# A Mamba-like layer with a quantized FFN on one core: the output bias moves from TensorE to GpSimd

## The chip, the cores and the metric
One core of one Trainium2 chip. The metric is the time of one execution on the device in microseconds; of several runs the median is given.

## The reference
The input x is (8, 1024, 512) f32. Each of 8 sequences goes through this, position by position where it says so:

```
x_proj, z = split(x @ W_in + b_in)            # 512 -> 2 x 1024
x_conv    = causal depthwise conv(x_proj, 4 taps) + conv_b
h_t       = tanh(x_conv_t @ A + h_{t-1})      # 16 states, 1024 steps one after the other
y_t       = h_t @ C^T + Dp * x_conv_t
a         = (sigmoid(z) * y) @ W_out + b_out  # 1024 -> 512
x1        = layernorm(x + a)
hn        = layernorm(x1) * gamma + beta
f         = silu(hn @ dequant(fc1_q) + fc1_bias)      # 512 -> 2048
x2        = x1 + 0.5 * (f @ dequant(fc2_q) + fc2_bias)  # 2048 -> 512
out       = layernorm(x2)
```

What the change is about is the one term `+ b_out`, a row of 512 numbers that is the same for every token.

## The kernel before
The 1024 positions are cut into 16 chunks of 64; with 8 sequences a chunk has 512 tokens (`TOK`), in TT = 4 tiles of 128. Weights stay in SBUF. Products of f32 data are made of f16 parts: a high part and a low part (what the high part leaves over), so that a product of the mixer is three matmuls (L1424, L1425, L1426 in `three`) and one of the FFN is two (fc1: L1546, L1547; fc2: L1556, L1557).

The kernel is a software pipeline written out by hand. First rounds fill it, then `rounds(body)` runs r = 2 to 15, and last rounds drain it. In round r four chunks are in work: `R.f` = r (input projection `x_proj`, convolution, scan), `R.m` = r-1 (gate projection `z_proj`, gating, output projection `out_proj`), `R.b` = r-2 (first residual and LayerNorm, then the FFN) and `R.d` = r-3 (second residual, last LayerNorm, store). A round begins with eight `x_proj` and the transposes (L1480, L1493), and goes on with 18 steps s. In step s TensorE makes the four fc1 groups of hidden tile s (s < 16) and the four fc2 groups of hidden tile s-2 (`LAG` = 2), with the products of `R.m` strewn in between. Every engine has its own instructions in a fixed order, and waits for others on semaphores that count; all that stands behind a waiting instruction on its engine waits too.

What each engine does in a step: ScalarE applies silu (L607, L608) and reads part of the fc2 groups out of PSUM, scaled, into `tmp` (L625). VectorE adds up fc1 groups (L1049) and most fc2 groups (L1069), does the convolution (L978, L983, L987) and makes the low part of the next chunk's x (`x_lo`, L931, in steps 14, 16 and 17: `X_LO`). GpSimd makes the low part of silu (`silu_lo`, L1321, in step s that of tile s-1, which fc2 reads in step s+1), of the gated y (`y_lo`, L1340), gates the first four tiles (L1336), adds `tmp` to `zT` (L1330) and takes the inverse square roots of the LayerNorms (L1310, L1315). SyncE's queue loads and stores; the load of x for the residual of `R.m` (L513) waits until the LayerNorm of `R.b` has left the tile `xr`.

The output projection of a chunk adds up in four PSUM banks, `acc_bank[t]`, one for each token tile, over k = 0 to 7. `out_bias` stands in it ahead of k = 1, in step 6 of a round: eight matmuls (L1630) of a row of ones times a row of the bias, in 32-row tiles of the array, one tile for each bank, high and low part of the bias. The rows are made once at the start by VectorE in `setup_bias` (L938 to L941) from `bout`, which is loaded into `f_ring`. `residual` (L1027) then reads the bank, scales it and adds `xr`, on VectorE, at the start of the next round.

Of the kernel before, what the change touches and what calls it, by code (L numbers as in the profile page):

```python
# [87 lines left out]
STEP_PREP = 14  # L88
STEP_PREP2 = 16
X_LO = {14: (0, 1), 16: (2,), 17: (3,)}  # L90

def chain_in_a(s):

# [86 lines left out]
def seq_block_kernel(nc, xT_d, x_d, win_d, wout_d, q1_d, q2_d, par_d, bout_d, b2_d, a_d, ct_d,  # L180
                     selu_d, selh_d, ident_d, out_d):
    ctx = ExitStack()
    with ctx:
        def sb(name, shape, dt):
            return ctx.enter_context(nc.sbuf_tensor(name, shape, dt))

        def sem(name):
            return ctx.enter_context(nc.semaphore(name))
# [11 lines left out]
        par = sb("par", [P, NPAR], F32)  # L200
        bz_half = par[:, COL_BIN + KE:COL_BIN + 2 * KE]
        dp_sc = par[:, COL_DP:COL_DP + KE]
        bias_hl = sb("bias_hl", [P, 2, D], F16)
        bias_one = sb("bias_one", [P, P], F16)
        b2_sc = sb("b2_sc", [P, KD], F32)
        neg_half = sb("neg_half", [P, 2, TT], F32)

# [55 lines left out]
        s_xhi = sem("xT_hi")  # L263
        s_xlo = sem("xT_lo")
        s_xres_in = sem("x_loaded")
        s_bias = sem("bias_rows_set")
        s_xp_ps = sem("xp_psum")
        s_xp = sem("xp_ready")
        s_conv = sem("conv_step")
# [50 lines left out]

        stage = [x1b[:, :, :].rearrange("p a b -> p (a b)"), ffn_tmp[:, :, :].rearrange("p a b -> p (a b)")]
        ct_raw = f_ring[0:3 * NS, 0:2, :, :].rearrange("p a b c -> p (a b c)").bitcast(F32)
        bout = f_ring[:, 2, :, :].rearrange("p a b -> p (a b)").bitcast(F32)
        xr_last = xT_ring[:, (LAST - 1) % 2, :, :, :].rearrange("p q k t -> p (q k t)").bitcast(F32)\
            .rearrange("p (a b) -> p a b", a=TT)
        xp_flat = xp[:, :, :, :].rearrange("p e b t -> p (e b t)")
# [115 lines left out]
        @block.sync  # L442
        def _(sp):
            def load_xT(c, half):
                if half == 0:
                    sp.wait_ge(s_U_ps, nth(c - 1, 1, 1))
                else:
                    sp.wait_ge(s_xhi, nth(c, 4, 2))
                    sp.wait_ge(s_xlo, nth(c, 4, 2))
                sp.dma_start(xT_raw, xT_d[c][:, 2 * half:2 * half + 2, :]).then_inc(s_xraw, 16)  # L450

            def load_piece(n):
                kind, k = PIECES[n]

                if n >= N_FLOAT + 2 + Q_POOL:
                    sp.wait_ge(s_wq_dve, n - 2 - N_FLOAT - Q_POOL + 1)
                elif n >= N_FLOAT + 2:
                    sp.wait_ge(s_wq, n - 2 - N_FLOAT + 1)
                elif n == 2:
                    sp.wait_ge(s_w0_lo, 2)  # L460
                elif n > 2:
                    sp.wait_ge(s_wconv, n - 2)
                dst = stage[n % 2]
                if n >= N_FLOAT:
                    dst = dst.bitcast(I32)
                src = stage_src(kind, k)
                if kind != "q1":
                    dst = dst.rearrange("p (a b) -> p a b", a=src.shape[1])
                sp.dma_start(dst, src).then_inc(s_stage[n % 2], 16)

            def load_first(c, half):
                k = slice(2 * half, 2 * half + 2)
                sp.dma_start(x_first[c][:, k, :], xT_d[c][:, k, :]).then_inc(s_xfirst[c][half], 16)

            def load_first_weights(half):
                w = slice(half * 2 * P, (half + 1) * 2 * P)
                sp.dma_start(w_first[half], win_d[:, :, w]).then_inc(s_w0[half], 16)

            load_first(0, 0)
            load_first_weights(0)  # L480
            sp.dma_start(par[:, :], par_d).then_inc(s_par, 16)
            load_first(0, 1)
            load_first_weights(1)
            load_piece(1)
            for half in range(2):
                load_first(1, half)
            for dst, src in ((a_sb[:, :, :], a_d), (selu[:, :], selu_d), (selh[:, :, :, :], selh_d),
                             (ct_raw, ct_d), (ident[:, :], ident_d), (bout, bout_d)):
                sp.dma_start(dst, src).then_inc(s_const, 16)
            sp.dma_start(b2_sc[:, :], b2_d[0:1, :].rearrange("o (k p) -> p (o k)", p=P),  # L490
                         allow_slow_non_contiguous=True).then_inc(s_const, 16)
            def store(c):
                sp.wait_ge(s_on, nth(c, 4, 4))
                sp.dma_start(out_d[c], x1b[:, :, :]).then_inc(s_out, 16)

            for n in range(2, 4):
                load_piece(n)
            sp.wait_ge(s_xlo, 4)
            sp.dma_start(xr[:, :, :], x_d[0]).then_inc(s_xres_in, 16)
            for n in range(4, len(PIECES)):  # L500
                load_piece(n)
            load_xT(2, 0)
            load_xT(2, 1)

            def body(R):
                if R.has_d:
                    store(R.d)
                if R.has_next:
                    load_xT(R.r + 1, 0)
                if R.has_m:  # L510
                    if ran(R.b):
                        sp.wait_ge(s_x1b, nth(R.b, 4, 4))
                    sp.dma_start(xr[:, :, :], x_d[R.m]).then_inc(s_xres_in, 16)  # L513
                if R.has_next:
                    load_xT(R.r + 1, 1)

            rounds(body)
            sp.wait_ge(s_z_ps, nth(LAST - 1, 8, 8))
            sp.wait_ge(s_xres_in, nth(LAST - 1, 16, 16))
            sp.dma_start(xr_last, x_d[LAST]).then_inc(s_xres_in, 16)  # L520
            store(LAST - 2)
            store(LAST - 1)
            for t in range(TT):
                sp.wait_ge(s_on, nth(LAST, 4, t + 1))
                sp.dma_start(out_d[LAST][:, t:t + 1, :], x1b[:, t:t + 1, :]).then_inc(s_out, 16)
            sp.wait_ge(s_out, 16 * (CHUNKS - 1 + TT))
# [370 lines left out]
        def _(dve):  # L897
# [33 lines left out]
                nc.vector.tensor_tensor(xT_ring[:, slot, 1, k, :], xT_raw[:, k % 2, :], xT_ring[:, slot, 0, k, :],  # L931
                                        ALU.subtract).then_inc(s_xlo, 1)

            def setup_bias():

                dve.wait_ge(s_pool0, 4)
                for t in range(TT):
                    nc.vector.memset(bias_one[32 * t:32 * t + 1, :], GATE_SCALE * W_SCALE).then_inc(s_bias, 1)  # L938
                nc.vector.tensor_copy(bias_hl[:, 0, :], bout).then_inc(s_bias, 1)
                dve.wait_ge(s_bias, TT + 1)  # L940
                nc.vector.tensor_tensor(bias_hl[:, 1, :], bout, bias_hl[:, 0, :],  # L941
                                        ALU.subtract).then_inc(s_bias, 1)

            def split_first(half):
                w = slice(half * 2 * P, (half + 1) * 2 * P)
                dve.wait_ge(s_w0[half], 16)
# [76 lines left out]
            def residual(c, t):  # L1023

                dve.wait_ge(s_o_ps, nth(c, 4, t + 1))
                dve.wait_ge(s_xres_in, nth(c, 16, 16))
                nc.vector.scalar_tensor_tensor(xr_of(c)[:, t, :], acc_bank[t][:, :], 1.0 / (GATE_SCALE * W_SCALE),  # L1027
                                               xr_of(c)[:, t, :], ALU.mult, ALU.add).then_inc(s_r, 1)

# [143 lines left out]
            def first_rounds():  # L1173
# [16 lines left out]
                keep_tail(0, 0)  # L1190
                keep_tail(0, 1)
                setup_ct()
                setup_bias()
                split_piece(5)
                for pair in range(3):
                    conv_pair(1, pair)
# [108 lines left out]

        @block.gpsimd
        def _(pool):
            def ln12_rstd(c):
                pool.wait_ge(s_ve[0], nth(c, 2, 2))
                nc.gpsimd.tensor_tensor(rstd[:, 0:2, :], veps[:, 0:2, :], neg_half[:, :, :], ALU.pow)\  # L1310
                    .then_inc(s_rs[0], 1)
# [37 lines left out]
            def body(R):  # L1349
# [4 lines left out]
                for s in range(STEPS):  # L1354
# [11 lines left out]
                        y_lo(R.m, (s - 1) // 2)  # L1366
                    if R.has_d and s == STEP_R2 + TT - 1:
                        ln3_rstd(R.d)

            nc.gpsimd.memset(neg_half[:, :, :], -0.5).then_inc(s_pool0, 1)  # L1370

            nc.gpsimd.memset(h3[:, :], 0.0).then_inc(s_pool0, 1)
            nc.gpsimd.memset(ct3[:, :], 0.0).then_inc(s_pool0, 1)
            nc.gpsimd.memset(bias_one[:, :], 0.0).then_inc(s_pool0, 1)
            pool.wait_ge(s_const, 16 * 7)
            pool.wait_ge(s_pool0, 4)
            for n in range(N_FLOAT, N_FLOAT + Q_POOL):
                ffn_weights(n)
            gate(0, 0, th_first[0])
# [2 lines left out]
                y_lo(0, e - 1)  # L1382
            for e in range(GATE_POOL - 1, KE):
                y_lo(0, e)
            rounds(body)

            def ln3_half_rstd(half):
# [5 lines left out]
            def last_rounds():  # L1393
                a = LAST - 1
                ln12_rstd(a)
                for g in range(TAIL):
                    if g == 12:
                        pool.wait_ge(s_x1b, nth(a, 4, 4))
# [22 lines left out]
        def _(pe):  # L1421
# [201 lines left out]
                nc.tensor.matmul(out[:, :], ct3[:, e * P:(e + 1) * P], h3[:, :],  # L1623
                                 start=True, stop=True).then_inc(s_c_ps, 1)

            def out_bias():
                for part in range(2):
                    for t in range(TT):
                        rows = slice(32 * t, 32 * t + 32)
                        nc.tensor.matmul(acc_bank[t][:, :], bias_one[rows, :], bias_hl[rows, part, :],  # L1630
                                         start=False, stop=False, tile_position=(32 * t, 0))

            def out_proj(c, k, t, before):
                if t == 0:
                    pe.wait_ge(*gated(s_yha, s_yhi, c, k))
                    pe.wait_ge(s_ylo, nth(c, 8, k + 1))
                if k == 0 and before:
                    pe.wait_ge(*before)
                if k == 1 and t == 0:
                    out_bias()  # L1640
                tok = slice(t * P, (t + 1) * P)
                mm = three(acc_bank[t][:, :], y_ring[:, k % 3, 0, tok], y_ring[:, k % 3, 1, tok],
                           wout[:, 0, k, :], wout[:, 1, k, :], k == 0, k == KE - 1)
# [73 lines left out]
            def first_rounds():  # L1717
# [23 lines left out]
                h_select(0)  # L1741
                z_proj_first(7)
                pe.wait_ge(s_ct, 2)
                pe.wait_ge(s_bias, TT + 2)
                for e in range(3):
                    ch_proj(0, e, work[CH_FIRST[e]], None)
                u_proj(1, work[2], None)
# [138 lines left out]
```

## Time and the profile before

| | |
|---|---|
| median of 3 runs | 2140.45 us (2139.52 to 2140.49) |
| the profiled execution | 2140.25 us, of which 2138.5 from first to last instruction |
| granted TensorE clock, mean | 0.995 |
| busy: TensorE, VectorE, ScalarE, GpSimd | 98%, 82%, 75%, 53% |
| L1630, the bias products | 128 matmuls, 379 ns each, 9.8 us busy in all, as they overlap |
| L1330, adds of one tile on GpSimd | 419, mean 1335 ns |
| GpSimd waiting for ScalarE's silu (L1321) | 465.9 us in 104 waits |

The busy share is that of one engine's instructions over the whole span. Matmuls are pipelined, so that one has a duration of some 380 ns where the next starts 216 ns later: the pace of TensorE is read from starts. PE is TensorE, PEld its weight loads, DVE VectorE, ACT ScalarE, POOL GpSimd, and SPq the queue of SyncE.

### The profile page before, as it was taken

How to read it: one execution, taken by the hardware profiler on the slowest of the kernel's cores; microseconds unless marked ns; L12 is line 12 of the kernel's file. 1: busy time of each engine (PE TensorE's matmuls, PEld its weight loads, DVE VectorE, ACT ScalarE, POOL GpSimd, SP SyncE). 2: the span in 40 equal slices, each digit the busy share in tenths (PEclk: the TensorE clock that was granted, in tenths of full speed). 3: DMA queues.
4: the chain of work that ended last, by engine and by line, in shares of the span. 5: the costliest groups of instructions: out<-in, count | busy, mean ns of one | idle time of the engine just before them, and what ended most of it. 6: DMA issues, size and time to landing. Idle time of an engine off the chain costs nothing.

```text
span 2138.5 us, 32353 instructions
## 1 busy us (share of the span) xinstructions
PE 2085.4 (98%) x10262; PEld 909.8 (43%) x10262; DVE 1763.1 (82%) x2808; ACT 1612.6 (75%) x3207; POOL 1124.8 (53%) x912
## 2 busy tenths in 40 slices
PE   8899999999999999999999999999999999999896
PEld 3344444444444444444444444444444444444332
DVE  8777887978878788887888879788787888876887
ACT  5777868787787877878778687877878778786576
POOL 0427366362754627556373663627546275563767
PEclk9999999999999999999999999999999999999999
DMA  6400001010000100001000010100001000010001
GB/s 217 148 11 13 28 21 40 1 50 11 30 31 1 50 11 30 30 21 41 1 31 30 20 40 1 51 11 29 31 1 50 11 30 30 21 40 1 21 1 40
DMA packets 15355, 68.19 MB, mean 32 GB/s; under 512 B 1952, under 2 KB 3616, under 8 KB 9936
## 3 DMA queue, kind: packets, MB, share of 16 engines
q1 hardware_dynamic: 15184, 66.10, 8.8%
q8 instruction: 83, 1.36, 0.3%
q14 instruction: 88, 0.72, 0.1%
HBM read 49.32 MB, written 16.78 MB: 31 GB/s over the span
## 4 chain that ended last, share of the span: by engine, by line
PE 78%; DVE 9%; issue 7%; ACT 2%; POOL 2%; DMA 1%; DVEq 0%; SPq 0%; ACTq 0%; POOLq 0%
PE work L1424 9%; PE work L1425 9%; PE work L1426 9%; PE work L1556 9%; PE work L1546 8%; PE work L1557 8%; PE work L1547 8%; PE acc L1424 4%; PE acc L1425 4%; PE acc L1426 4%; DVE ffn_tmp L1049 3%; PE acc L1480 1%; PE work L1575 1%; DVE zT L1069 1%; PE work L1493 1%
## 5 line engine op out<-in xcount | busy, mean ns | idle before, releaser
L1049 DVE SCALAR_TENSOR_TENSOR ffn_tmp<-work,par,ffn_tmp 128x512 f32<-128x512 f32 x768 | 573.5, 747 | 157.3 <-PE work L1547 126.4
L1330 POOL TENSOR_TENSOR zT<-zT,tmp 128x512 f32<-128x512 f32 x419 | 555.6, 1335 | 150.7 <-ACT tmp L625 147.3
L1321 POOL TENSOR_TENSOR f_ring<-ffn_tmp,f_ring 128x512 f16<-128x512 f32 x256 | 296.6, 1159 | 466.2 <-ACT f_ring L608 465.9
L1069 DVE SCALAR_TENSOR_TENSOR zT<-work,par,zT 128x512 f32<-128x512 f32 x541 | 401.5, 745 | 135.4 <-PE work L1557 134.6
L625 ACT ACTIVATE tmp<-work,par 128x512 f32<-128x512 f32 x419 | 286.0, 684 | 242.2 <-PE work L1557 239.0
L1556 PE MATMUL work<-f_ring,q 128*128 128x512 f16 x1024 | 390.2, 381 | 11.7 <-DVE zT L1069 2.3
L1557 PE MATMUL work<-f_ring,q 128*128 128x512 f16 x1024 | 388.6, 379 | 0.0
L1424 PE MATMUL work<-xT_ring,win 128*128 128x512 f16 x992 | 376.5, 380 | 2.9 <-issue 1.9
L1425 PE MATMUL work<-xT_ring,win 128*128 128x512 f16 x992 | 376.0, 379 | 0.0
L1426 PE MATMUL work<-xT_ring,win 128*128 128x512 f16 x992 | 376.0, 379 | 0.0
L1546 PE MATMUL work<-nT,q 128*128 128x512 f16 x960 | 365.3, 381 | 9.9 <-DVE ffn_tmp L1049 4.3
L1547 PE MATMUL work<-nT,q 128*128 128x512 f16 x960 | 364.3, 379 | 0.0
L652 ACT ACTIVATE h_sb<-h_sb,u_sb 128x1 f32<-128x1 f32 x1024 | 299.8, 293 | 27.8
L594 ACT ACTIVATE ffn_tmp<-work,par 128x512 f32<-128x512 f32 x256 | 198.0, 773 | 65.0 <-PE work L1547 63.7
L1340 POOL TENSOR_TENSOR y_ring<-gy,y_ring 128x512 f16<-128x512 f32 x128 | 148.5, 1160 | 184.9 <-DVE y_ring L1102 184.9
L1424 PE MATMUL acc<-wout,y_ring 128*128 128x512 f16 x512 | 194.8, 380 | 3.6 <-POOL y_ring L1340 3.4
L1425 PE MATMUL acc<-wout,y_ring 128*128 128x512 f16 x512 | 194.8, 380 | 0.0
L1426 PE MATMUL acc<-wout,y_ring 128*128 128x512 f16 x512 | 194.8, 380 | 0.0
L983 DVE SCALAR_TENSOR_TENSOR conv_acc<-xp,par,conv_acc 128x512 f32<-128x512 f32 x256 | 188.6, 780 | 0.0
L1556 PEld LDWEIGHTS work<-f_ring,q 128*128 128x128 f16 x1024 | 99.7, 97 | 205.6 <-DVE ffn_tmp L1049 41.6
L1546 PEld LDWEIGHTS work<-nT,q 128*128 128x128 f16 x960 | 93.8, 98 | 161.1 <-DVE gy L1088 15.1
L607 ACT ACTIVATE ffn_tmp<-ffn_tmp 128x512 f32<-128x512 f32 x256 | 159.3, 622 | 0.4 <-DVE ffn_tmp L1049 0.4
(138 smaller groups left out, 2715.4 us busy)
## 6 DMA issues: line engine op xcount, KB each, us to landing
xr<-x_dram SPq DMA_DIRECT2D x15, 1024.0 KB, 4.8
out_dram<-x1b SPq DMA_DIRECT2D x15, 1024.0 KB, 3.8
conv_acc<-xT_dram SPq DMA_DIRECT2D x28, 512.0 KB, 3.7
x1b<-q_dram SPq DMA_DIRECT2D x4, 1024.0 KB, 5.1
ffn_tmp<-q_dram SPq DMA_DIRECT2D x4, 1024.0 KB, 4.8
ffn_tmp<-win_dram SPq DMA_DIRECT2D x2, 1024.0 KB, 9.0
xr<-xT_dram SPq DMA_DIRECT2D x2, 512.0 KB, 5.1
x1b<-win_dram SPq DMA_DIRECT2D x2, 512.0 KB, 6.2
```

Of the source, the lines that this page charges most:

```text
L652: nc.scalar.activation(h_sb[:, t + 1:t + 2], h_sb[:, t:t + 1], ACT.Tanh, bias=u_sb[:, t:t + 1]).then_inc(s_h, 1)
L1049: nc.vector.scalar_tensor_tensor(fa[:, s % 2, :], bank(c, "fc1", (s, g))[:, :], col(COL_S1 + KD * s + g), fa[:, s % 2, :], ALU.mult, ALU.a ...
L1069: nc.vector.scalar_tensor_tensor(zT[:, m, :], src[:, :], scale, zT[:, m, :], ALU.mult, ALU.add).then_inc(s_zd, 1)
L1321: nc.gpsimd.tensor_tensor(f_ring[:, q, 1, :], fs[:, s % 2, :], f_ring[:, q, 0, :], ALU.subtract).then_inc(s_flo, 1)
L1330: nc.gpsimd.tensor_tensor(zT[:, m, :], zT[:, m, :], tmp[:, m - 2, :], ALU.add).then_inc(s_zp, 1)
L1424: nc.tensor.matmul(out, lhs_hi, rhs_hi, start=start, stop=False)
L1425: nc.tensor.matmul(out, lhs_hi, rhs_lo, start=False, stop=False)
L1426: return nc.tensor.matmul(out, lhs_lo, rhs_hi, start=False, stop=stop)
L1546: nc.tensor.matmul(out, w, nT_of(c)[:, 0, g, :], start=True, stop=False)
L1547: nc.tensor.matmul(out, w, nT_of(c)[:, 1, g, :], start=False, stop=True).then_inc(s_p1, 1)
L1556: nc.tensor.matmul(out, w, f_ring[:, q, 0, :], start=True, stop=False)
L1557: nc.tensor.matmul(out, w, f_ring[:, q, 1, :], start=False, stop=True).then_inc(s_p2, 1)
```

## The change
`out_bias` and `setup_bias` go, with their tiles, their memset and the wait on `s_bias`. The bias, now a tile of its own and 128 rows of the same 512 numbers, is added by GpSimd to the residual input: `x_bias(c, t)` adds `bout` to token tile t of x, in place, and `residual` waits for `s_xb`, which counts these additions, where it waited for the load. In a round GpSimd does t = 0, 1 at the end of step 13 and t = 2, 3 at the end of step 15. For chunk 0 the four stand between `y_lo` in the first rounds, for the last chunk behind `ln12_rstd` at the start of the last rounds.

```
+X_BIAS = {13: (0, 1), 15: (2, 3)}
...
-        bias_hl = sb("bias_hl", [P, 2, D], F16)
-        bias_one = sb("bias_one", [P, P], F16)
+        bout = sb("bout", [P, D], F32)
...
-        bout = f_ring[:, 2, :, :].rearrange("p a b -> p (a b)").bitcast(F32)
...
-            def setup_bias():
-
-                dve.wait_ge(s_pool0, 4)
-                for t in range(TT):
-                    nc.vector.memset(bias_one[32 * t:32 * t + 1, :], GATE_SCALE * W_SCALE).then_inc(s_bias, 1)
-                nc.vector.tensor_copy(bias_hl[:, 0, :], bout).then_inc(s_bias, 1)
-                dve.wait_ge(s_bias, TT + 1)
-                nc.vector.tensor_tensor(bias_hl[:, 1, :], bout, bias_hl[:, 0, :],
-                                        ALU.subtract).then_inc(s_bias, 1)
...
             def residual(c, t):
 
                 dve.wait_ge(s_o_ps, nth(c, 4, t + 1))
-                dve.wait_ge(s_xres_in, nth(c, 16, 16))
+                dve.wait_ge(s_xb, nth(c, 4, t + 1))
...
         def _(pool):
+            def x_bias(c, t):
+                pool.wait_ge(s_xres_in, nth(c, 16, 16))
+                x = xr_of(c)[:, t, :]
+                nc.gpsimd.tensor_tensor(x, x, bout[:, :], ALU.add).then_inc(s_xb, 1)
+
...
                     if R.has_d and s == STEP_R2 + TT - 1:
                         ln3_rstd(R.d)
+                    if R.has_m:
+                        for t in X_BIAS.get(s, ()):
+                            x_bias(R.m, t)
...
-            nc.gpsimd.memset(bias_one[:, :], 0.0).then_inc(s_pool0, 1)
...
             for e in range(GATE_POOL - 1, KE):
                 y_lo(0, e)
+                if e < GATE_POOL - 1 + TT:
+                    x_bias(0, e - GATE_POOL + 1)
...
                 ln12_rstd(a)
+                for t in range(TT):
+                    x_bias(LAST, t)
...
-                if k == 1 and t == 0:
-                    out_bias()
...
-                pe.wait_ge(s_bias, TT + 2)
```

## Rows read from the trace of the kernel before

**Rows 1.** The page: busy us (share of the span) and instructions.
```profile
PE 2085.4 (98%) x10262; PEld 909.8 (43%) x10262; DVE 1763.1 (82%) x2808; ACT 1612.6 (75%) x3207; POOL 1124.8 (53%) x912
```
**Rows 2.** The chain that ended last, its longest pieces: start us, us, what.
```profile
112.49 1.88 issue
...
258.64 1.90 PE acc L1480 x16
...
1817.07 1.90 PE acc L1480 x16
```
**Rows 3.** Timeline around the bias products: start us, us, engine, line.
```profile
1079.40 0.38 PE L1623 MATMUL work<-h,ct 128*128 128x512 f16 x1
...
1079.71 0.61 PE L1630 MATMUL acc<-bias_hl,bias_one 32*128 32x512 f16 x8
...
1080.26 0.39 PE L1424 MATMUL acc<-wout,y_ring 128*128 128x512 f16 x1
```
**Rows 4.** Timeline of GpSimd in one round; in brackets idle time and its releaser.
```profile
1054.46 1.16 POOL L1321 TENSOR_TENSOR f_ring<-ffn_tmp,f_ring 128x512 f16<-128x512 f32 x1 [23.93 <-ACT f_ring L608]
...
1128.42 2.50 POOL L1330 TENSOR_TENSOR zT<-zT,tmp 128x512 f32<-128x512 f32 x2
...
1132.00 2.66 POOL L1330 TENSOR_TENSOR zT<-zT,tmp 128x512 f32<-128x512 f32 x2
...
1145.76 1.27 POOL L1330 TENSOR_TENSOR zT<-zT,tmp 128x512 f32<-128x512 f32 x1 [0.72 <-ACT tmp L625]
1146.99 1.16 POOL L1321 TENSOR_TENSOR f_ring<-ffn_tmp,f_ring 128x512 f16<-128x512 f32 x1
```
**Rows 5.** Timeline of TensorE in steps 15 and 17 of that round.
```profile
1139.35 0.38 PE L1556 MATMUL work<-f_ring,q 128*128 128x512 f16 x1
...
1148.89 0.38 PE L1426 MATMUL acc<-wout,y_ring 128*128 128x512 f16 x1
1149.11 0.38 PE L1556 MATMUL work<-f_ring,q 128*128 128x512 f16 x1
```
**Rows 6.** Timeline of VectorE in step 16 of that round.
```profile
1148.90 0.68 DVE L931 TENSOR_TENSOR xT_ring<-conv_acc,xT_ring 128x512 f16<-128x512 f32 x1
```
**Rows 7.** Timeline of step 4 of that round, GpSimd and VectorE.
```profile
1072.72 3.33 POOL L1330 TENSOR_TENSOR zT<-zT,tmp 128x512 f32<-128x512 f32 x2 [0.55 <-ACT tmp L625]
...
1073.82 1.10 DVE L987 SCALAR_TENSOR_TENSOR xp<-xp,par,conv_acc 128x512 f32<-128x512 f32 x1
...
1074.84 1.23 DVE L1020 SCALAR_TENSOR_TENSOR nmr<-mv,rstd 128x4 f32<-128x4 f32 x1
```
**Rows 8.** Timeline of the first rounds, GpSimd and TensorE.
```profile
85.73 1.15 POOL L1340 TENSOR_TENSOR y_ring<-gy,y_ring 128x512 f16<-128x512 f32 x1
...
87.13 0.38 PE L1424 MATMUL acc<-wout,y_ring 128*128 128x512 f16 x1 [2.46 <-POOL y_ring L1340]
...
91.40 0.38 PE L1623 MATMUL work<-h,ct 128*128 128x512 f16 x1
...
96.14 0.38 PE L1424 MATMUL acc<-wout,y_ring 128*128 128x512 f16 x1 [0.91 <-POOL y_ring L1340]
```
**Rows 9.** Windows: stretch, its length, busy of PE, PEld, DVE, ACT, POOL, PEclk, DMA.
```profile
88.00:91.00 3.00, 3.00 (x9) 1.08 (x8) 0.00 (x0) 1.85 (x6) 2.28 (x2) 0.50 0.23 96
112.00:114.00 2.00, 0.49 (x3) 0.00 (x0) 2.00 (x2) 1.80 (x7) 0.00 (x0) 1.00 0.00 0
```
**Rows 10.** Timeline of the first rounds, VectorE, and TensorE's wait for it.
```profile
49.60 0.90 DVE L938 MEMSET bias_one<- 1x128 f16 x4
...
51.61 1.22 DVE L924 TENSOR_SCALAR wout<-ffn_tmp 128x2048 f16<-128x2048 f32 x1
...
77.21 0.19 PE L1599 MATMUL work<-h_hi,selh 128*48 128x64 f16 x1 [1.51 <-DVE h_lo L1078]
```
**Rows 11.** The load of x in that round: first and last start, then landing.
```profile
L513 SPq DMA_DIRECT2D xr<-x_dram x1: 328/328/328, 1121.6 to 1121.6; - x1
...
DMA to landing us min/median/max: 4.9/4.9/4.9
```

More of the change, by code:

```diff
@@ L265, in seq_block_kernel @@
         s_xres_in = sem("x_loaded")
-        s_bias = sem("bias_rows_set")
+        s_xb = sem("x_plus_bias")
         s_xp_ps = sem("xp_psum")
@@ L487, in _ @@
             for dst, src in ((a_sb[:, :, :], a_d), (selu[:, :], selu_d), (selh[:, :, :, :], selh_d),
-                             (ct_raw, ct_d), (ident[:, :], ident_d), (bout, bout_d)):
+                             (ct_raw, ct_d), (ident[:, :], ident_d), (bout[:, :], bout_d)):
                 sp.dma_start(dst, src).then_inc(s_const, 16)
@@ L1192, in first_rounds @@
                 setup_ct()
-                setup_bias()
                 split_piece(5)
@@ L1373, in _ @@
             nc.gpsimd.memset(ct3[:, :], 0.0).then_inc(s_pool0, 1)
-            nc.gpsimd.memset(bias_one[:, :], 0.0).then_inc(s_pool0, 1)
             pool.wait_ge(s_const, 16 * 7)
-            pool.wait_ge(s_pool0, 4)
+            pool.wait_ge(s_pool0, 3)
             for n in range(N_FLOAT, N_FLOAT + Q_POOL):
@@ L1624, in ch_proj @@
                                  start=True, stop=True).then_inc(s_c_ps, 1)
[L1626 to L1631, printed above, removed]
             def out_proj(c, k, t, before):
```

## Prediction
> **What bounds the kernel now.** I read the busy shares first: TensorE is busy 98% of the span, VectorE 82%, ScalarE 75%, GpSimd 53% [rows 1]. Next the chain of work that ended last, where one pattern of work returns with a fixed period: the transposes at L1480 start at 258.64 us in round 3 and at 1817.07 in round 15, which is 12 periods of 129.87 us [rows 2]. So the 14 rounds (`rounds`, r = 2 to 15) are alike, and what is read in one of them counts 14 times. Then the timeline of one round, TensorE's matmul starts: nearly all follow each other some 0.216 us apart, as 1148.89 and 1149.11 do [rows 5], and what is left of idle time, 2% by the shares, is 2.6 us of a period in pieces of tenths. In the rounds TensorE sets the end. A microsecond taken from its queue is a microsecond gained, and one that it waits is lost, unless the engines behind it were late already. They were not late where it matters: in step 15 GpSimd waits for ScalarE, which waits for TensorE (0.72 us of idle time at 1145.76 [rows 4]).
>
> **What the change takes from TensorE.** The eight 32-row products of L1630 stand between the matmul of L1623 at 1079.40 and the L1424 at 1080.26 [rows 3]: 0.86 us from start to start where two neighbours elsewhere need 0.216. So the group costs 0.645 us, not eight times 0.38, since its products overlap (0.61 us for all eight). In chunk 0 the group stands ahead of a wait for GpSimd (0.91 us idle at 96.14 [rows 8]), which covers it: nothing gained. In the 14 rounds and the last rounds TensorE is dense around it: 15 x 0.645 = -9.7 us.
>
> **What it takes from VectorE.** `setup_bias` runs from 49.60 to 51.61 [rows 10], 2.0 us, in a stretch in which VectorE is never idle up to `h_parts`, and TensorE waits for that at 77.21 for 1.51 us [rows 10]. I take the smaller, -1.5 us (from 0 to -2.0). GpSimd's memset at the very start is covered, since GpSimd then waits for the weights to land.
>
> **What it adds to GpSimd.** Each `x_bias` adds two 128x512 f32 tiles of SBUF into one, like the adds of L1330. One of these starts at 1145.76 and the instruction behind it, with no idle time between, at 1146.99 [rows 4]: 1.23 us. Of 64 additions each group of four has its own place:
>
> Chunk 0: four adds between `y_lo` in the first rounds, where GpSimd waits for VectorE before most of them. They may hold up VectorE's gate products: +0.5 (0 to 2.5). Last chunk: four adds, 4.9 us, after `ln12_rstd`, where GpSimd then sits idle for over 20 us in a normal round (23.93 us before 1054.46 [rows 4]): 0 (up to +1, if the LayerNorm shift is held up).
>
> Step 13 (t = 0, 1): the adds start when the two of L1330 from 1132.00 end, at 1134.6, and end at 1137.1. The `silu_lo` of step 14 then starts at 1137.1 at the latest and ends at 1138.3 (1.16 us, as the one at 1146.99); TensorE reads it at 1139.35 [rows 4, 5]. Covered by about 1 us: 0. If that cover were gone, it would cost what it overruns by.
>
> Step 15 (t = 2, 3): this is the place. After the add of L1330 at 1145.76 comes `silu_lo` of step 16 at 1146.99, with no idle time before it, ending at 1148.15. TensorE reads its result (fc2, k = 15) at 1149.11, with a matmul of L1426 at 1148.89 just ahead and no gap [rows 4, 5]. Now two adds stand ahead of it. Queued behind the waiting matmul are the last half of the output projection, the rest of fc2 and the next round's `x_proj`, that is, everything. Also VectorE's `x_lo` (L931) of step 16 begins at 1148.90, inside the second add (1148.22 to 1149.45) [rows 6]. It has two inputs in SBUF, as the add has. What such a pair does is seen at 1072.7: two adds of L1330 took 3.33 us where the pair at 1128.42 took 2.50 [rows 4], and the L987 and the L1020 of VectorE that fell on them took 1.10 us and, for only 4 elements a row, 1.23 us [rows 7]. VectorE waits for the end of the running add, gets its turn, and GpSimd's next instruction waits for it. So `silu_lo` also waits for L931, 0.68 us long, of which I count 0.66.
>
> Sum for one round: 1148.15 + 2.46 + 0.66 = 1151.27 for the end of `silu_lo`. From a GpSimd result to the matmul that waited for it took 0.25 us (86.88 to 87.13 [rows 8]), which gives 1151.52 against 1149.11: a new stall of 2.41 us. The 0.645 saved earlier moves TensorE and GpSimd alike here, so it does not close or widen it. In round 15 there is no next chunk and no `x_lo`: 1.75 us. Bounds: 1.75 in every round (no collision) to 2.41. I take the collision, since L931 begins 0.3 us or more inside the add.
>
> On this the Trainium skill ("SBUF — State Buffer", section "Who interferes with whom") says that a VectorE instruction with two SBUF inputs contends with a GpSimd instruction that reads SBUF, and that the loser is blocked for the whole instruction. By that rule the trace agrees at 1072.7, and it speaks against putting these adds beside `x_lo`; with it the stall is the 2.41 us, without it 1.75.
>
> Is the stall given back? VectorE's residuals, LayerNorm and convolution follow fc2's last groups and shift along, and ScalarE and VectorE reach the next fc1 waiting for TensorE. I give back nothing. `residual` itself now waits for `s_xb`, but the adds end near 1149.5, and on VectorE the residuals stand behind fc2's last groups, which TensorE only starts at 1149.11. The load of x is issued at 1121.6 and lands 4.9 us later [rows 11], ahead of 1134.6.
>
> The clock: TensorE stood still 2.46 us before 87.13, after a sparse stretch, and from 88 to 91 its granted clock was 0.50, the 1.2 GHz level; where a matmul has 0.43 us instead of 0.216. The spell ends with the L1623 at 91.40: some 3.4 us with 8 matmuls, where full speed has 16, so 1.7 us lost [rows 8, 9]. At 112.49 it stood still 1.9 us [rows 2], after dense work, and the clock stayed at 1.00 [rows 9]. A lone stall of 2.41 us lies at the upper one of these. I let 5 of 13 rounds pay: +8.5 us (0 to 13 x 1.7 = 22).
>
> The Trainium skill ("TensorE: Matmul & The Clock Gate", section "HAM oscillation — how this bites in real kernels") tells of a kernel in which a wait that returns in every tile put the clock down every time. By that all 13 would pay. The row at 112 speaks for fewer; no row here shows a lone stall of 2.4 us.
>
> **The sum**, against the profiled execution's own 2140.25 us (span 2138.5 and 1.75 around it; 0.2 below the median shown): -9.7 - 1.5 + 0.5 + 13 x 2.41 + 1.75 = +22.4, so 2162.6; with the clock's 8.5, 2171.1. On the median's footing about 2171.
>
> **The rivals.** (1) As above, but the clock never falls: 2162.6 (2158 to 2166). For it: the row at 112. (2) The clock falls in nearly all 13 rounds: 2162.6 + 22 = 2184.7. It is the upper end of the first case. (3) The adds delay `silu_lo`, but `x_lo` doesn't collide: 14 x (1.75 - 0.645) - 0.65 - 1.0 = +13.8, 2154. It holds if L931 starts before the add or the two don't block each other here. (4) The other side, faster: `silu_lo` has more room than its end and TensorE's start show. The place is fc2, k = 15, and it decides at 0.76 + 0.645 = 1.4 us of delay, 0.76 being the room from 1148.15 + 0.2 to 1149.11. With two adds of under 0.7 us each the change gains; with none of the stall it gives -9.7 - 1.0, 2129.6. Against it: the add of the same form at 1145.76 took 1.27 us, and no idle time stands ahead of `silu_lo` [rows 4]. (5) The stall is paid, but half or more of it is absorbed by the 2.6 us of gaps later in the round: 2140 to 2150. Against it: what TensorE waits for in those gaps itself starts after TensorE.
>
> **How the numbers follow.** The first case, stall with the clock falling in some or all rounds (2164 to 2186): 0.45. Rival 1: 0.22. Rival 3: 0.12. Rival 5: 0.09. Rival 4: 0.12. About 0.2% (4.3 us) is what a measurement of this kernel can tell from no change. The likeliest case has 2171 as its time. The range, 2150 to 2186, takes in the first case and rivals 1 and 3. Faster 0.12; the same 0.03 out of rival 5; slower 0.85.
>
> **What would show each step.** L1630 gone, and L1424 0.22 us after L1623 in step 6. A period of L1480 of 131.5 us or more where it was 129.87. In the chain or the waits a new entry, fc2's L1556 waiting for GpSimd's f_ring, of 2 us, 14 times. L931 of step 16 taking 1.2 us instead of 0.68 in 13 rounds. Granted clock 0.50 for some us right after a stall, in some rounds. TensorE's wait for h_lo near 77 gone. I am wrong if TensorE does not wait at fc2 k = 15, or if the period shrinks to 129.2.

## The result, and the profile after

The changed kernel takes 2160.26 us (median of 6, 2158.2 to 2163.29) against 2140.47 us (median of 6): a ratio of 1.0091, 95% interval 1.008 to 1.0103. It is slower by 0.9%, on the side and in the range that was forecast, 11 us short of the forecast 2171 and 2 us from rival 1 (2162.6), the stall without the fall of the clock. The profiled execution of the changed kernel has a span of 2161.5 us and a time of 2163.29, the slowest of its six; the other five lie 1.6 to 5.1 us below. 1.7 us of its time is a spell at half of TensorE's clock in the first rounds, which is shown further down.

First the page, busy us and share of the span, then the chain that ended last, its long pieces in order of time. L1479 is now the line of the transposes that was L1480.

```profile
PE 2080.3 (96%) x10134; PEld 908.4 (42%) x10134; DVE 1773.5 (82%) x2802; ACT 1612.8 (75%) x3207; POOL 1209.0 (56%) x975
```
```profile
262.78 1.90 PE acc L1479 x16
...
1838.06 1.90 PE acc L1479 x16
```

From 262.78 to 1838.06 are 12 periods of 131.27 us, where [rows 2] had 129.87. TensorE has less to do (5.1 us less busy) and needs 1.40 us longer for a round. GpSimd is busy for 84 us more.

Next the timeline of one round, steps 15 to 17, GpSimd, VectorE and TensorE: start us, us, engine, line. L1299 is `x_bias`, L1314 `silu_lo` (it was L1321), L930 `x_lo` (L931), L1555 the first matmul of an fc2 group (L1556).

```profile
1157.67 1.28 POOL L1323 TENSOR_TENSOR zT<-zT,tmp 128x512 f32<-128x512 f32 x1 [0.71 <-ACT tmp L624]
...
1158.91 2.50 POOL L1299 TENSOR_TENSOR xr<-xr,bout 128x512 f32<-128x512 f32 x2
...
1160.81 0.38 PE L1425 MATMUL acc<-wout,y_ring 128*128 128x512 f16 x1
1160.81 1.14 DVE L930 TENSOR_TENSOR xT_ring<-conv_acc,xT_ring 128x512 f16<-128x512 f32 x1
...
1161.37 1.60 POOL L1314 TENSOR_TENSOR f_ring<-ffn_tmp,f_ring 128x512 f16<-128x512 f32 x1
...
1163.07 0.38 PE L1555 MATMUL work<-f_ring,q 128*128 128x512 f16 x1 [1.88 <-issue]
```

In [rows 4, 5] the add of L1330 was followed at once by `silu_lo`, and the L1426 by the L1556 0.22 us later. Now 2.46 us of additions stand between the former, `silu_lo` takes 1.60 us instead of 1.16, and 2.26 us lie between the latter: a stall of 2.04 us. It ends 0.10 us after `silu_lo` does (1162.97). The profile calls it "issue", idle time for which it found no releaser, so the list of waits does not name GpSimd. That GpSimd is the cause is seen from the matmul starting right behind `silu_lo`, and from the experiments. `x_lo` takes 1.14 us instead of the 0.68 of [rows 6]. The list of waits, with total, number of times and longest (14 times in the rounds; the fifteenth, 1.7 us in the last rounds, is there in the kernel before too):

```profile
PE work L1555 <- issue: 27.6, 15, 1.9
```

In step 6 the products of bias rows are gone, and the matmuls on either side start 0.21 us apart, where [rows 3] had 0.86:

```profile
1091.97 0.38 PE L1622 MATMUL work<-h,ct 128*128 128x512 f16 x1
1092.18 0.38 PE L1423 MATMUL acc<-wout,y_ring 128*128 128x512 f16 x1
```

The clock, by windows of TensorE alone (stretch, its length, TensorE's busy time, granted clock, DMA): 1.00 behind the stall of a round, and 0.50 only once more than before, in the first rounds, behind a wait of 2.6 us that ends at 115.42. From there to the matmuls of L1574 at 191.97 are 76.55 us, against 74.86 in experiment 2 below, where the clock stays at 1.00: the spell costs 1.7 us. The last window shows a spell in the last rounds, which the kernel before has too; the single line below is the matmul behind the wait.

```profile
118.00:120.00 2.00, 2.00 (x6) 0.50 0.00 0
1162.00:1164.00 2.00, 0.93 (x5) 1.00 0.00 0
1164.00:1166.00 2.00, 2.00 (x11) 1.00 0.00 0
1166.00:1168.00 2.00, 2.00 (x11) 1.00 0.00 0
...
2056.00:2058.00 2.00, 2.00 (x6) 0.50 0.00 0
```
```profile
115.42 0.38 PE L1423 MATMUL work<-xT_ring,win 128*128 128x512 f16 x1 [2.62 <-issue]
```

And the first rounds, GpSimd and VectorE, where the additions of chunk 0 stand:

```profile
95.97 1.72 POOL L1299 TENSOR_TENSOR xr<-xr,bout 128x512 f32<-128x512 f32 x1
96.61 1.37 DVE L1091 CAST y_ring<-gy 128x512 f16<-128x512 f32 x1
...
105.95 1.72 POOL L1299 TENSOR_TENSOR xr<-xr,bout 128x512 f32<-128x512 f32 x1
...
108.25 0.43 DVE L1091 CAST y_ring<-gy 128x512 f16<-128x512 f32 x1
```

The same conversion takes 1.37 us beside an addition and 0.43 us alone.

### The profile page after: what moved, and what is told of

It reads as the page before. It is cut to its first block, busy times and chain, and to the rows that moved or that the text cites. A ratio compares the mean times of both kernels' runs of the same rounds, so it can differ in the third digit from the quotient of the medians.

```text
span 2161.5 us, 32154 instructions
## 1 busy us (share of the span) xinstructions
PE 2080.3 (96%) x10134; PEld 908.4 (42%) x10134; DVE 1773.5 (82%) x2802; ACT 1612.8 (75%) x3207; POOL 1209.0 (56%) x975
## 4 chain that ended last, share of the span: by engine, by line
PE 77%; DVE 9%; issue 8%; ACT 3%; POOL 2%; DMA 1%; DVEq 0%; SPq 0%; ACTq 0%; POOLq 0%
PE work L1423 9%; PE work L1424 9%; PE work L1425 9%; PE work L1555 9%; PE work L1545 8%; PE work L1556 8%; PE work L1546 8%; PE acc L1423 4%; PE acc L1424 4%; PE acc L1425 4%; DVE ffn_tmp L1038 3%; PE acc L1479 1%; PE work L1574 1%; DVE zT L1058 1%; PE work L1492 1%
## 5 line engine op out<-in xcount | busy, mean ns | idle before, releaser
L1314 POOL TENSOR_TENSOR f_ring<-ffn_tmp,f_ring 128x512 f16<-128x512 f32 x256 | 302.9, 1183 | 442.5 <-ACT f_ring L607 442.3
L1555 PE MATMUL work<-f_ring,q 128*128 128x512 f16 x1024 | 390.2, 381 | 37.5 <-issue 27.6
L1556 PE MATMUL work<-f_ring,q 128*128 128x512 f16 x1024 | 388.5, 379 | 0.0
L1555 PEld LDWEIGHTS work<-f_ring,q 128*128 128x128 f16 x1024 | 99.7, 97 | 236.4 <-issue 51.8
```

Of the source, the lines that this page charges most:

```text
L1314: nc.gpsimd.tensor_tensor(f_ring[:, q, 1, :], fs[:, s % 2, :], f_ring[:, q, 0, :], ALU.subtract).then_inc(s_flo, 1)
L1555: nc.tensor.matmul(out, w, f_ring[:, q, 0, :], start=True, stop=False)
L1556: nc.tensor.matmul(out, w, f_ring[:, q, 1, :], start=False, stop=True).then_inc(s_p2, 1)
```

## The experiments

All start from the changed kernel. "Period" is the distance of one round's transposes from the next one's, the mean of the 12 from round 3 to round 15. Experiments 1 to 4, 5 to 7, and 8 and 9 were run on three different chips; each ratio is to the kernel before on the same chip.

**1. Both late adds behind `silu_lo`.**
```
-X_BIAS = {13: (0, 1), 15: (2, 3)}
+X_BIAS = {13: (0, 1), 16: (2, 3)}
```


> The two adds of step 15 go to the end of step 16, behind the low half of the last silu tile. My theory, that TensorE waits at fc2 k = 15 for that tile and loses 2.04 us in each of 14 rounds: the wait goes, 2160.3 - 28.6 = 2131.7 us; since the second add would now run when x_lo of step 17 starts, which the next round's first projection reads, up to 0.6 us a round may come back, so 2131 to 2140, period of the round 129.2 to 129.9 us. Rival, that GpSimd's added work costs time wherever it stands: 2160, period 131.3.

Measured: 2137.79 us, ratio to the kernel before 0.999 (0.9981 to 0.9999), period 129.66 us. The stall at k = 15 is gone, and the smaller one that was expected has come in its place. The timeline, GpSimd, VectorE and TensorE, and the wait:

```profile
1148.33 2.49 POOL L1299 TENSOR_TENSOR xr<-xr,bout 128x512 f32<-128x512 f32 x2
1149.80 1.57 DVE L930 TENSOR_TENSOR xT_ring<-conv_acc,xT_ring 128x512 f16<-128x512 f32 x1
...
1151.52 0.38 PE L1423 MATMUL work<-xT_ring,win 128*128 128x512 f16 x1 [0.27 <-DVE xT_ring L930]
```
```profile
PE work L1423 <- DVE xT_ring L930: 3.6, 13, 0.3
```

`x_lo` takes 1.57 us, as it begins while the adds run, and the next round's projection waits for it, 13 times: its matmul starts 0.65 us after the one before it instead of 0.22, which is the 0.44 us of period above experiment 2.

**2. One in step 16, one in step 17.**
```
+X_BIAS = {13: (0, 1), 16: (2,), 17: (3,)}
```


> As the run before, but one add at the end of step 16 and one at the end of step 17, so that neither runs beside x_lo. My theory: no wait at fc2 k = 15 and none at the next projection, period 129.87 - 0.65 = 129.22 us, time 2131 to 2133 us. Rival, GpSimd's added work as such: 2160.

Measured: 2132.09 us, ratio 0.9963 (0.995 to 0.9975), period 129.22 us. The additions of the rounds now cost nothing (experiment 3 has the same period), and the kernel is faster than before. GpSimd's added work as such costs TensorE nothing; its place does.

**3. No bias.** `X_BIAS` is empty, both other places go, and `residual` waits for the load. The output bias is left out of the result.

> Leaves the output bias out altogether: no adds, and no products of bias rows. My theory: period 129.22 us, 2131.7 less what the four adds of chunk 0 cost at the start (0 to 2.5 us), 2129 to 2132 us. Rival, that the removal of the 32-row products is worth nothing because VectorE or ScalarE are late anyway: period 129.87, 2137 to 2140 us.

Measured: 2128.7 us, ratio 0.9951 (0.9938 to 0.9963), period 129.22 us. That is 0.65 us below the 129.87 of the kernel before: what the removal of the eight products gives. And it is the same as in experiment 2, so the additions of the rounds are hidden there.

**4. `x_lo` of step 16 made short.**
```
+                w = slice(0, 8 if k == 2 and c > 2 else TOK)
```
with `w` for `:` in its three operands. Most of the low part of x in k = 2 is left out.

> The changed kernel, but x_lo of step 16 works on 8 of 512 columns (it leaves out most of the low part of x in k = 2 from chunk 3 on). My theory, that the port which x_lo and the adds share holds the silu half back by a further 0.44 us in 13 rounds: period 131.27 - 0.44 = 130.83 us, 2160.3 - 5.7 = 2154.5 us. Rival, that the collision costs VectorE alone and not the stall: 2160.

Measured: 2154.36 us, ratio 1.0069 (1.0057 to 1.0082), period 130.81 us, 0.47 below the changed kernel. The timeline of VectorE, GpSimd and TensorE:

```profile
1155.40 0.62 DVE L931 TENSOR_TENSOR xT_ring<-conv_acc,xT_ring 128x8 f16<-128x8 f32 x1
1155.94 1.16 POOL L1315 TENSOR_TENSOR f_ring<-ffn_tmp,f_ring 128x512 f16<-128x512 f32 x1
...
1157.20 0.38 PE L1556 MATMUL work<-f_ring,q 128*128 128x512 f16 x1 [1.43 <-issue]
```

`silu_lo` (here L1315) is back at 1.16 us, and the 8 columns of `x_lo` still take 0.62 us, since VectorE waits for the end of the running add. So each side waits for the other, and what `silu_lo` waits for `x_lo` makes 0.47 us of the period.

**5. Three adds in step 15.**
```
+X_BIAS = {13: (0,), 15: (1, 2, 3)}
```


> One add in step 13 and three in step 15, where the change has two and two. My theory of the stall: 1.23 us longer in each of 14 rounds, so 3.3 us; period 132.50 and 2160.3 + 17.2 = 2177.5 us if TensorE's clock stays up. If a lone stall of 3.3 us takes the clock down, which the 2.04 us of the changed kernel did not, each such round loses 1.7 us more, up to 2201 us with granted clock 0.50 after the stalls. Rival, the stall is not made of the adds: 2160.

Measured: 2189.78 us, ratio 1.023 (1.0215 to 1.0245). From round 3 to round 14 the periods alternate: 132.49 in one round, 133.75 to 133.92 in the next. The chain and, in two rounds, the windows of TensorE:

```profile
928.55 1.90 PE acc L1479 x16
...
1062.32 1.90 PE acc L1479 x16
...
1194.82 1.90 PE acc L1479 x16
```
```profile
1038.00:1042.00 4.00, 1.27 (x6) 0.95 0.00 0
1042.00:1044.00 2.00, 1.63 (x4) 0.50 0.00 0
1044.00:1046.00 2.00, 2.00 (x8) 0.74 0.00 0
1170.00:1174.00 4.00, 3.07 (x15) 1.00 0.00 0
1174.00:1176.00 2.00, 0.00 (x0) 1.00 0.00 0
1176.00:1178.00 2.00, 1.84 (x9) 1.00 0.00 0
...
1974.00:1976.00 2.00, 2.00 (x5) 0.50 0.00 0
```

The 132.49 is the one add more (131.27 + 1.22): the stall is made of the adds, 3.26 us now. In 8 of 14 rounds (2, 4, 6 and so on to 14, and then 15 as well, the last line) the granted clock falls to 0.50 at the end of the stall or just after it, which makes the period 1.3 to 1.4 us longer, not 1.7, as a part of the slow spell lies in the stall itself (the clock is down before 1042.37, when the matmuls resume). In the six rounds between it stays at 1.00 behind the same stall. This is one execution of four: two others took 3.6 and 5.8 us longer, with a mean granted clock of 0.989 and 0.988 where this one has 0.990, so there it fell more often, most likely.

**6. One add in step 15, three in step 13.**
```
+X_BIAS = {13: (0, 1, 2), 15: (3,)}
```


> Three adds in step 13 and one in step 15. My theory: the silu half of step 16 is ready 1.23 us later than before and has 0.86 us of room, a stall of 0.4 us at k = 15; the one of step 14 ends some 0.25 us after TensorE wants it at k = 13. Period 129.22 + 0.65 = 129.87, time 2140 to 2142 us, a tie with the kernel before. Rival, step 13 has no room for a third add and the stall there is over 1 us: 2155 or more.

Measured: 2140.17 us, ratio 0.9998 (0.9989 to 1.0007), period 129.82 us: the tie that was worked out. The timeline shows both small waits of TensorE, at k = 13 and at k = 15.

```profile
1134.09 3.74 POOL L1299 TENSOR_TENSOR xr<-xr,bout 128x512 f32<-128x512 f32 x3
1137.78 1.18 POOL L1314 TENSOR_TENSOR f_ring<-ffn_tmp,f_ring 128x512 f16<-128x512 f32 x1
1139.05 0.38 PE L1555 MATMUL work<-f_ring,q 128*128 128x512 f16 x1 [0.30 <-POOL f_ring L1314]
```
```profile
1149.17 0.38 PE L1555 MATMUL work<-f_ring,q 128*128 128x512 f16 x1 [0.20 <-issue]
```

**7. Experiment 2, and chunk 0 moved.**
```
                 y_lo(0, e - 1)
+                if e < 3:
+                    x_bias(0, e - 1)
...
-                if e < GATE_POOL - 1 + TT:
-                    x_bias(0, e - GATE_POOL + 1)
+                if e in (3, 6):
+                    x_bias(0, 1 + e // 3)
```


> One add in step 16 and one in step 17, as in the second run, and the four adds of chunk 0 in gaps in which GpSimd and VectorE both wait (two between the first gates, one behind y_lo of e = 3, one behind e = 6). My theory: the adds of chunk 0 hold back VectorE's gate products and conversions by 1 to 2 us, so 2132.1 - 1.5 = 2130.6 us (the run without any bias: 2128.7). Rival, the start is set by the landing of weights: no difference, 2132.

Measured: 2130.78 us, ratio 0.9954 (0.9941 to 0.9968), and in a later set of runs (experiment 9) 2129.95, ratio 0.9946 (0.9932 to 0.9959). Experiment 2 had 2132.09 and 0.9963. The medians lie 1.3 us apart on the side expected, and the intervals of the ratios overlap, so the times do not settle it. Nor does the place of round 3, as the start moves by itself. The stretch around these adds does: from the matmul on `conv_acc` ahead of them to the first projection matmul behind them, here for experiment 2 and then for experiment 7:

```profile
83.49 0.43 PE L1587 MATMUL work<-conv_acc,selu 128*32 128x64 f32 x16 [0.72 <-ACT conv_acc L629]
...
115.19 0.38 PE L1423 MATMUL work<-xT_ring,win 128*128 128x512 f16 x1 [2.26 <-issue]
```
```profile
82.88 0.43 PE L1589 MATMUL work<-conv_acc,selu 128*32 128x64 f32 x16 [0.72 <-ACT conv_acc L629]
...
112.89 0.38 PE L1425 MATMUL work<-xT_ring,win 128*128 128x512 f16 x1 [1.87 <-issue]
```

That is 31.70 us with the adds in their first place and 30.01 with them moved. The other profiles agree: 31.4 to 31.8 in experiments 1, 4, 5 and 6 (32.3 in the changed kernel's own profile), 29.9 to 30.0 in 8 and 9, and 29.63 without any addition in experiment 3. So the move gives some 1.7 us.

**8. Also the last chunk moved**, and 9, the kernel of 7 beside it.
```
                 ln12_rstd(a)
+                pool.wait_ge(s_nm[0], nth(a, 1, 1))
                 for t in range(TT):
                     x_bias(LAST, t)
```


> As the run with the start moved, and in the last rounds GpSimd waits until VectorE has made the LayerNorm shift before it adds the bias to the last chunk. My theory: those four adds hold up VectorE's low part of h and the shift, which read two tiles of SBUF, by 1.0 us (the transposes of the last rounds come 125.49 us after those of round 15, 124.45 in the run without any bias), so 1.0 us less than the run beside it, about 2129.8, distance 124.5. Rival, the distance comes from elsewhere: no difference.

> The kernel with the start moved once more, to be compared with the run beside it on one chip: 2130.8 us, distance 125.49.

Measured: 2129.69 us, ratio 0.9945 (0.9933 to 0.9958), beside 2129.95 for experiment 9. The distance from round 15's transposes to those of the last rounds is 124.43 us, as in the kernel without any bias (124.45), and 125.49 beside it. What caused it, GpSimd and VectorE in experiment 7, then in experiment 8 (the last chunk's x lies in a part of the tile `xT_ring`):

```profile
1928.09 4.94 POOL L1299 TENSOR_TENSOR xT_ring<-xT_ring,bout 128x512 f32<-128x512 f32 x4
1928.11 1.33 DVE L1067 TENSOR_TENSOR h_lo<-h_sb,h_hi 128x64 f16<-128x64 f32 x1
1929.36 1.31 DVE L1009 SCALAR_TENSOR_TENSOR nmr<-mv,rstd 128x4 f32<-128x4 f32 x2
```
```profile
1929.55 0.23 DVE L1067 TENSOR_TENSOR h_lo<-h_sb,h_hi 128x64 f16<-128x64 f32 x1
1929.69 0.23 DVE L1009 SCALAR_TENSOR_TENSOR nmr<-mv,rstd 128x4 f32<-128x4 f32 x2
1930.00 4.97 POOL L1299 TENSOR_TENSOR xT_ring<-xT_ring,bout 128x512 f32<-128x512 f32 x4 [0.44 <-DVE nmr L1009]
```

VectorE's `h_lo`, and the pair of shifts behind it, take 0.23 us each, and 1.33 and 1.31 us beside the adds. The mechanism and its 1.06 us are in the profile; at the end the two medians differ by 0.3 us, less than either kernel's own spread of 1.5 to 2.6 us. So the kernels of experiments 7 and 8 can't be told apart by their times; both beat the kernel before by 0.5%, 9.5 to 12 us.

## Why the prediction was right, and where it was not

**The products of bias rows, -0.645 us each time.** Right: period 129.22 in experiments 2, 3, 7, 8 and 9 against 129.87, that is 0.65. With the last chunk, 15 times: -9.8 us.

**`setup_bias`, -1.5.** In experiment 3 the transposes of round 3 come 2.43 us earlier than in the kernel before; 0.65 of that is round 2's products, 1.8 remain. The start moves by itself from one execution to the next (256.02 in experiment 9, 258.08 in 8, with the same first rounds), so this difference alone would not carry it. A shorter distance does: from TensorE's matmuls of L1575 at 40.73 to its matmul on `conv_acc` at 84.24, ahead of any addition, are 43.51 us in the kernel before, and 41.5 to 41.9 in nine of the ten profiles without `setup_bias` (42.95 in experiment 8). The wait for `h_lo` near 77 is gone. So it gives 1.8 us, 0.3 more than forecast.

**The stall at fc2 k = 15, 2.41 us.** The mechanism, place and count were right: removed by moving two adds (experiments 1, 2), in step with the number of adds (0.36, 2.04 and 3.26 us for one, two and three in step 15, in experiment 6, the changed kernel and experiment 5, each as the distance of the matmul starts less 0.22). The second add brings 1.23 us and the collision with `x_lo`, the third 1.22. The size was 0.37 less, 2.04. Two of its terms were too large: from `silu_lo` to the matmul 0.10 us, where 0.25 was taken from a single wait in the first rounds; and `silu_lo` was held back by 0.44 us, where 0.66 was taken. `x_lo` ends at 1161.95, 0.58 us after the adds, and `silu_lo` 1.02 us after that, where it takes 1.16 undisturbed: some of its own start passes while it waits.

**The collision with `x_lo`.** Right. Rival 3 (no collision, 2154) is refuted: the collision is in the trace (1.14 us for L930) and is worth 0.47 us a round (experiment 4). Round 15, without an `x_lo`, stalls 1.57 us by the distances (127.06 against 125.49); 1.75 was forecast. The Trainium skill ("SBUF — State Buffer", section "Who interferes with whom") says that of a VectorE instruction with two SBUF inputs and a GpSimd instruction that reads SBUF one is blocked until the other has ended. The traces agree in both directions: 8 columns of L931 took 0.62 us (experiment 4), and beside the whole of it GpSimd's `silu_lo` took 1.60 us instead of 1.16.

**Step 13, 0.** Right: `silu_lo` of step 14 ends in time, and a third add there brings 0.30 us of wait (experiment 6), so the room was about one add.

**Nothing is given back.** Right: rival 5 is refuted, and rival 4 with it, since the adds took 1.23 us each and `silu_lo` had no more room than was read. The period grew by 2.04 - 0.65 = 1.39 us by the terms and by 1.40 as measured.

**The clock, 5 of 13 rounds at 1.7, +8.5.** This is the step that failed. With a stall of 2.04 us the granted clock fell in no round of the profiled execution (the lowest of the windows from the end of round 2 to that of round 15 is 0.97 or more). The other five executions have a mean granted clock of 0.995 to 0.997, the profiled one 0.994, so nothing suggests that it fell more often in them: rival 2 is refuted too. I had put the stall near the wait of 2.46 us at the start, after which the clock did fall; that wait came after a sparse stretch (three shorter waits in the 10 us before it, the one of 1.51 us of [rows 10] among them). Whether this is the reason is not shown. The other row of the prediction turned out to be the right one to go by. The 1.88 us at 112.49 [rows 2] and the 2.46 us are idle time by the profile, counted from the modelled end of a matmul; by the distance of starts, as 2.41 was reckoned, they are 0.16 us more. Counted as idle time the stall is 1.88 us, just what the row at 112.49 has, behind which the clock stayed at 1.00.

Experiment 5 shows that the mechanism exists in the rounds: behind a stall of 3.26 us the clock fell in 7 of 13 of them, at 1.3 to 1.4 us each, and behind the 2.80 us of round 15 (no `x_lo` there) it fell too. Single cases between the two stand in the first rounds (idle time by the profile, by which the two stalls are 1.88 and 3.10 us): behind the wait of 2.62 us that ends at 115.42 the clock fell, and in the same place behind 1.93 to 2.31 us, in experiments 1, 2, 4, 5 and 6, it did not. But the length of a wait does not decide alone. In the last rounds TensorE has several waits of 0.5 to 1.4 us, of the same lengths within 0.01 us in experiments 8 and 9; the clock fell behind them in the profile of experiment 8, as in those of the kernel before and the changed one, and in none of the other eight. It cost 1.3 us (95.33 us from one group of transposes to the next, 94.05 in experiment 9). What decides between such cases stays open here, so a number of rounds that pay could only be guessed.

On this the Trainium skill ("TensorE: Matmul & The Clock Gate", section "HAM oscillation — how this bites in real kernels") tells of a wait for a DMA of some 3 to 5 us, longer than the one here, that returns and takes the clock down each time. Of the stalls of this case, the one of 2.04 us never did, and that of 3.26 us did in about half of the rounds; the measurement decides.

**The additions of chunk 0, +0.5, and of the last chunk, 0.** Both too small. Between experiments 2 and 3 the transposes of round 3 differ by 2.6 us. Of this 0.5 is there before the first addition; the stretch around chunk 0's adds is 2.1 us longer (31.70 against 29.63). I had not counted that a conversion with a single input in SBUF (0.43 against 1.37 us) also waits. The last chunk's adds cost 1.06 us, through VectorE's `h_lo` and LayerNorm shift, the upper bound that I had named.

Put together with these measured terms: -9.8 - 1.8 + 2.1 + 1.1 + 13 x 2.04 + 1.6 = +19.7 us, on 2140.25 that is 2160.0, with a median of 2160.26 measured. That it comes this near is partly luck, as the start alone moves by up to 2 us. The likeliest case as forecast did not come; rival 1 did, and its 2162.6 is as near as it is because its errors cancel in part (stall -5, chunk 0's adds +1.6, last chunk +1.1, `setup_bias` -0.3). The range held because it was wide enough for both.

## What to carry to other kernels

Work that is moved to an idle engine is priced by its place in that engine's queue: ask, for the instruction right behind it, how long before its reader it ends now, and compare that with the length of what is put ahead. Here an engine that is idle for 47% of the span had under 1 us of room at one place, and enough for an add one step on: the same additions made the kernel 0.9% slower than before in the one place and 0.4% faster in the other (experiment 2). Then ask which VectorE instructions fall on the added GpSimd instructions, as even those of 4 elements a row are held up by 1.1 us.

## What the runs showed of the hardware

The granted clock of TensorE stayed at 1.00 behind 13 stalls of 2.04 us and one of 1.6, one in each round, and fell to 0.50 behind 7 of 13 stalls of 3.26 us. Behind the same row of waits of 0.5 to 1.4 us in the last rounds, alike within 0.01 us, it fell in experiment 8's profile and not in experiment 9's. A conversion of VectorE from f32 to f16 with one SBUF input took 1.37 us beside a GpSimd add and 0.43 us without. GpSimd's result reached the waiting matmul in 0.10 us in the rounds, where the first rounds had 0.25.
